# Attention projections in halves over all steps, loads in head order, spare expert blocks handed to small experts

**Profile.** How to read it: one execution, slowest core, us unless ns; L and a number is a source line. 1 busy time by engine, 2 the same in 40 slices (tenths; PEclk the granted TensorE clock), 3 DMA queues, 4 the chain that set the end, 5 groups by cost and what they waited for, 6 DMA issues and landing times.

```text
span 1683.6 us, 43719 instructions; the slowest of 8 cores (1643.6 to 1683.6 us)
## 1 busy us (share of the span) xinstructions
PE 1480.5 (88%) x16473; PEld 1083.9 (64%) x16473; DVE 856.9 (51%) x1498; ACT 630.3 (37%) x1939; POOL 518.7 (31%) x487
## 2 busy tenths in 40 slices
PE   4899899873799997997997999999999789999981
PEld 3676666652677775775775777777767566676650
DVE  1577777766344643343343344444445446456654
ACT  0467777772233332332332233333323223233331
POOL 2033333231232322232222223332344334444331
PEclk9999999975899999999999999999999889999995
DMA  9634532166106779779679777777978998822233
GB/s 168 118 67 110 110 91 52 39 122 117 33 14 133 162 148 185 154 157 185 142 151 175 148 150 151 145 144 142 162 175 199 183 220 174 190 86 81 86 127 112
DMA packets 70265, 223.41 MB, mean 133 GB/s; under 512 B 40176, under 2 KB 40688, under 8 KB 61616
## 3 DMA queue, kind: packets, MB, share of 16 engines
q0 software_dynamic: 59408, 187.37, 57.8%
q1 hardware_dynamic: 10656, 33.25, 5.5%
HBM read 1391.51 MB, written 33.03 MB: 846 GB/s over the span
## 4 chain that ended last, share of the span: by engine, by line
PE 74%; DMA 12%; DVE 4%; issue 4%; ACT 4%; POOL 1%; another core or an unknown queue 0%; DVEq 0%; ACTq 0%; POOLq 0%; SPq 0%
PE ps_h L590 31%; PE ps_y L601 30%; DMA w<-wf,wid 8%; PE ps_f L473 6%; DMA wA<-wq 3%; ACT probs L647 2%; PE ps_f L478 2%; PE ps_t L517 2%; DVE nmax L748 2%; ACT pT L655 1%; PE ps_s L502 1%; PE ps_x L578 1%; PE ps_av L532 1%; DVE hotr L872 0%
## 5 line engine op out<-in xcount | busy, mean ns | idle before, releaser
L687 ACT ACTIVATE hT<-ps_h,b1s 128x128 bf16<-128x128 f32 x1248 | 356.6, 368 | 806.6 <-PE ps_h L590 731.9
L933 DVE TENSOR_TENSOR y_acc<-ps_y,y_acc 128x512 f32<-128x512 f32 x546 | 372.9, 690 | 532.8 <-PE ps_y L601 508.7
L590 PE MATMUL ps_h<-xb,w 128*128 128x128 bf16 x6240 | 396.8, 223 | 66.3 <-DMA w<-wf,wid 54.5
L590 PEld LDWEIGHTS ps_h<-xb,w 128*128 128x128 bf16 x6240 | 376.0, 100 | 109.1 <-issue 75.3
L601 PE MATMUL ps_y<-w,hT 128*128 128x512 bf16 x1560 | 371.4, 381 | 4.2 <-issue 2.9
L449 POOL DMA_INDIRECT w<-wf,wid x190 | 189.7, 998 | 507.1 <-PE ps_y L601 356.1
L590 PEld LDWEIGHTS ps_h<-xb,wA 128*128 128x128 bf16 x3744 | 220.1, 98 | 31.4 <-issue 4.5
L601 PEld LDWEIGHTS ps_y<-w,hT 128*128 128x128 bf16 x1560 | 144.9, 98 | 145.6 <-issue 9.2
L590 PE MATMUL ps_h<-xb,wA 128*128 128x128 bf16 x3744 | 230.1, 220 | 2.7 <-issue 2.5
L601 PE MATMUL ps_y<-wA,hT 128*128 128x512 bf16 x936 | 226.0, 384 | 2.2 <-DVE y_acc L933 1.5
L449 POOL DMA_INDIRECT wA<-wf,wid x114 | 112.8, 990 | 264.6 <-PE ps_y L601 259.7
(11 more groups left out here) (160 smaller groups left out, 854.3 us busy)
## 6 DMA issues: line engine op xcount, KB each, us to landing
yrows<-y_acc SPq DMA_DIRECT2D x39, 512.0 KB
xpre<-xr SPq DMA_DIRECT2D x16, 512.0 KB, 4.4
w<-wf POOLq DMA_DIRECT2D x4, 2048.0 KB
wA<-wf POOLq DMA_DIRECT2D x3, 2048.0 KB
xt_s<-xT POOLq DMA_DIRECT2D x9, 512.0 KB, 5.5
x1rows<-x1b SPq DMA_DIRECT2D x16, 256.0 KB, 2.2
w<-wf,wid POOLq DMA_INDIRECT x190
w<-wf POOLq DMA_DIRECT2D x1, 2304.0 KB
```

Of the source, the lines that this page charges most:

```text
L590: mm = t.matmul(ps_h[n % 2][:, fc, :], slot[s][:, 512 * dc + 128 * fc:512 * dc + 128 * fc + 128], xb[:, b % RX, dc, :], start=(dc == 0), s ...
L687: a = s.activation(out=hT[:, n % 3, fc, :], in_=ps_h[n % 2][:, fc, :], func=AF.Gelu, bias=b1s[:, b % RB, 4 * sl + fc:4 * sl + fc + 1])
L933: v.tensor_tensor(out=acc, in0=ps_y[:, 2 * (n % 2) + dh, :], in1=acc if s else slot[0][:, SLW + 512 * dh:SLW + 512 * dh + 512], op=ALU.add ...
```

**Timings so far.**

- time, median of 3 runs: 1681.8 us (1680.6 to 1849.46)
- profiled execution, its own time: 1685.15 us
- span of the slowest core (core 1): 1683.6 us
- spans of the 8 cores: 1643.6 to 1683.6 us
- PE / DVE / ACT / POOL busy: 88% / 51% / 37% / 31%
- chain that ended last: PE 74%, DMA 12%, DVE 4%, issue 4%, ACT 4%

**Computes.**

```python
# x [2, 8192, 1024], 16 heads of 64, windows of 128 tokens
q, k, v = split(x @ w_qkv)
# each window attends to itself and its two neighbours (384 keys)
scores = einsum(q * scale, k_ctx); attn = softmax(where(valid, scores, -1e9))
x = layernorm(x + attn @ v_ctx)
# 8 experts, the two with the highest gate of each token, 1024 -> 4096 -> 1024
gate_probs = softmax(x @ Wg + bg); topk_probs, topk_idx = top_k(gate_probs, 2)
h = gelu(x @ W1[e] + b1[e]); y = h @ W2[e] + b2[e]
x = layernorm(x + sum over the two experts of weight * y)
```

**Patch.** Three things change. The projection fills are half as wide (one pair of heads, or 256 columns of the values, in place of 512 columns of a bank), so there are twice as many. 18 half fills stand ahead of step 0 where 18 whole ones stood, 18 more are in steps 0 to 3, and the others are put as late as their use allows, at most one or two in a step, up to step 123. The loads of weights ahead of step 0 come in the order in which pairs of heads are used, and the first loads of slots 3, 4, 5 and 7 are issued later. In the ranking, an expert with four blocks or fewer gets one more block, as long as unused ones are left, so that fewer or none are left behind expert 7. The number of blocks stays 39, and the order of the units stays the same.

```diff
--- before.py
+++ after.py
@@ -31,51 +31,52 @@
 RY, RX, RB = 6, 6, 8
 
 
-def first_fill():
+def first_pair(p):
+    return [("k", 0, p, 0), ("k", 1, p, 0), ("q", 0, p, 0)]
+
+
+def first_quarter(r):
+    return [("v", 0, r, 0), ("v", 0, r, 1), ("v", 1, r, 0)]
+
+
+FIRST = first_pair(0) + first_pair(1) + first_quarter(0) + first_quarter(1) + first_pair(2) + first_pair(3)
+EARLY = [first_pair(4), first_pair(5), first_quarter(2) + first_quarter(3), first_pair(6) + first_pair(7)]
+
+
+def due():
 
     out = []
-    for j in range(4):
-        out += [("k", 0, j, 0), ("k", 1, j, 0)]
-    for half in range(2):
-        out += [("v", c, i, half) for c in range(2) for i in range(2)]
-    out += [("q", 0, 0, 0), ("q", 0, 1, 0)]
-    return out
-
-
-def chunk_fill(c):
-    return ([("k", c, j, 0) for j in range(4)] + [("v", c, i, half) for i in range(2) for half in range(2)]
-            + [("q", c, j, 0) for j in range(4)])
+    for c in range(1, NCK):
+        for p in range(8):
+            if c > 1:
+                out.append((16 * (c - 1) + p - 5, "k", c, p, 0))
+            out.append((16 * (c - 1) + 8 + p - 4, "q", c, p, 0))
+        for i in range(1 if c == 1 else 0, 2):
+            out += [(16 * (c - 1) + 8 * i + 2 * r - 3, "v", c, r, i) for r in range(4)]
+    return sorted(out)
 
 
 def step_fill():
 
 
-    steps = [[] for _ in range(NP)]
+    steps = [list(row) for row in EARLY] + [[] for _ in range(NP - len(EARLY))]
+    for at, kind, c, p, i in reversed(due()):
+        while len(steps[at]) >= (2 if at < 16 else 1 + at % 2):
+            at -= 1
+        assert at >= len(EARLY)
+        steps[at].insert(0, (kind, c, p, i))
     for w in range(NW):
-        for kind, at in (("x", 8 * w + 15), ("g", 8 * w + 17)):
+        for kind, at in (("x", 8 * w + 16), ("g", 8 * w + 18)):
             if at < NP:
                 steps[at].append((kind, w, 0, 0))
-    todo = [("q", 0, 2, 0), ("q", 0, 3, 0)] + [("q", 1, j, 0) for j in range(4)]
-    todo += chunk_fill(2)[:4] + chunk_fill(2)[4:]
-    at = 0
-    for item in todo:
-        while len(steps[at]) >= (1 if at < 12 else 2):
-            at += 1
-        steps[at].append(item)
-        if at >= 12:
-            at += 0
-    for c in range(3, NCK):
-        at = 16 * (c - 2)
-        for item in chunk_fill(c):
-            while steps[at]:
-                at += 1
-            steps[at].append(item)
     return steps
 
 
-FIRST = first_fill()
 STEPS = step_fill()
-LAST = [(kind, w, 0, 0) for w in range(NW) for kind, at in (("x", 8 * w + 15), ("g", 8 * w + 17)) if at >= NP]
+LAST = [(kind, w, 0, 0) for w in range(NW) for kind, at in (("x", 8 * w + 16), ("g", 8 * w + 18)) if at >= NP]
 FILL = FIRST + [f for row in STEPS for f in row] + LAST
 FILL_AT = {f: n for n, f in enumerate(FILL)}
 assert len(FILL_AT) == len(FILL)
@@ -242,6 +243,8 @@
     r16 = sb(stk_R, "r16", [128, 8, NW], F32)
     nbt = sb(stk_R, "nbt", [128, 8, 16], F32)
     nb8 = sb(stk_R, "nb8", [128, 4, 8], F32)
+    npad = sb(stk_R, "npad", [128, 3, 8], F32)
+    nfree = sb(stk_R, "nfree", [128, 2], F32)
     posf = sb(stk_R, "posf", [128, 2, NW], F32)
     blki = sb(stk_R, "blki", [128, 2, 32], I32)
     tabs = sb(stk_R, "tabs", [128, NBLK], F32)
@@ -331,20 +334,32 @@
         def x_chunk(c):
             e.dma_start(out=xt_s[:, c % 3].rearrange("p c t -> p (c t)"), in_=xTd[c]).then_inc(xt_in[c % 3], 16)
 
+        def k_weights(j):
+            e.dma_start(out=slot[3][:, 2048 * j:2048 * (j + 1)], in_=wkd[j]).then_inc(wk_in[j], 16)
+
+        def q_weights(j):
+            e.dma_start(out=slot[4][:, 2048 * j:2048 * (j + 1)], in_=wqd[j]).then_inc(wq_in[j], 16)
+
+        def v_weights(half):
+            e.dma_start(out=slot[5][:, 4096 * half:4096 * (half + 1)], in_=wvd[half]).then_inc(wv_in[half], 16)
+
         x_chunk(0)
-        e.dma_start(out=slot[3][:, 0:2048], in_=wkd[0]).then_inc(wk_in[0], 16)
+        k_weights(0)
         x_chunk(1)
-        for j in range(1, 4):
-            e.dma_start(out=slot[3][:, 2048 * j:2048 * (j + 1)], in_=wkd[j]).then_inc(wk_in[j], 16)
+        q_weights(0)
+        v_weights(0)
         e.dma_start(out=cb[:], in_=cbd).then_inc(cb_in, 16)
         e.dma_start(out=mask_s[:].rearrange("p a k -> p (a k)"), in_=maskd).then_inc(mask_in, 16)
+        k_weights(1)
+        q_weights(1)
+        k_weights(2)
+        q_weights(2)
+        v_weights(1)
+        k_weights(3)
+        q_weights(3)
         e.dma_start(out=wg_s[:].rearrange("p c e -> p (c e)"), in_=wgd).then_inc(wg_in, 16)
-        for half in range(2):
-            e.dma_start(out=slot[5][:, 4096 * half:4096 * (half + 1)], in_=wvd[half]).then_inc(wv_in[half], 16)
-        for j in range(4):
-            e.dma_start(out=slot[4][:, 2048 * j:2048 * (j + 1)], in_=wqd[j]).then_inc(wq_in[j], 16)
-            if j == 0:
-                x_chunk(2)
+        x_chunk(2)
+
         def first_expert(s):
             e.dma_start(out=slot[s], in_=wfd[s][0:128, :]).then_inc(w_in[s], 16)
 
@@ -377,12 +392,12 @@
                 x_chunk(c)
             if it in (4, 20, 36, 52):
                 first_expert((0, 1, 2, 6)[it // 16])
-            if it == NP - 16:
-                e.wait_ge(fill_done, max(FILL_AT[f] for f in FILL if f[0] in "kvq") + 1)
-                for s in (3, 4, 5):
-                    first_expert(s)
-        e.wait_ge(sc_done, NP)
-        first_expert(7)
+            if it == NP - 12:
+                e.wait_ge(fill_done, max(FILL_AT[f] for f in FILL if f[0] == "k") + 1)
+                first_expert(3)
+            if it == NP - 5:
+                e.wait_ge(fill_done, max(FILL_AT[f] for f in FILL if f[0] == "q") + 1)
+                first_expert(4)
 
         def rows(b):
 
@@ -435,6 +450,8 @@
 
         rows(0)
         rows(1)
+        e.wait_ge(fill_done, max(FILL_AT[f] for f in FILL if f[0] == "v") + 1)
+        first_expert(5)
         e.wait_ge(wid_done, 1)
         nxt = 2
         for n, (b, s) in enumerate(UNITS):
@@ -442,6 +459,9 @@
                 rows(nxt)
                 nxt += 1
             last_moves(n)
+            if n == 4:
+                e.wait_ge(sc_done, NP)
+                first_expert(7)
             if b + 1 < NBLK:
                 e.wait_ge(y_done, 2 * n + 2)
                 if s == 0:
@@ -466,16 +486,16 @@
                 t.wait_ge(xt_in[c % 3], 16 * (c // 3 + 1))
             if kind in "kq":
                 wt = wk_s if kind == "k" else wq_s
-                t.wait_ge((wk_in if kind == "k" else wq_in)[a], 16)
+                t.wait_ge((wk_in if kind == "k" else wq_in)[a // 2], 16)
                 c0, c1 = (0, 256) if kind == "k" else q_cols(c)
-                for i in range(2):
-                    for dc in range(8):
-                        mm = t.matmul(bank[:, 256 * i:256 * i + c1 - c0], wt[:, a, dc, 128 * i:128 * i + 128],
-                                      xt_s[:, c % 3, dc, c0:c1], start=(dc == 0), stop=(dc == 7))
+                for dc in range(8):
+                    mm = t.matmul(bank[:, 0:c1 - c0], wt[:, a // 2, dc, 128 * (a % 2):128 * (a % 2) + 128],
+                                  xt_s[:, c % 3, dc, c0:c1], start=(dc == 0), stop=(dc == 7))
             elif kind == "v":
-                t.wait_ge(wv_in[half], 16)
+                t.wait_ge(wv_in[a // 2], 16)
                 for dc in range(8):
-                    mm = t.matmul(bank[:], xt_s[:, c % 3, dc, 128 * a:128 * a + 128], wv_s[:, half, dc, :],
+                    mm = t.matmul(bank[:, 0:256], xt_s[:, c % 3, dc, 128 * half:128 * half + 128],
+                                  wv_s[:, a // 2, dc, 256 * (a % 2):256 * (a % 2) + 256],
                                   start=(dc == 0), stop=(dc == 7))
             elif kind == "x":
                 t.wait_ge(x1_done, c + 1)
@@ -483,6 +503,7 @@
                     mm = t.transpose(bank.ap().bitcast(BF16)[:, 128 * dc:128 * dc + 128],
                                      x1b[:, c % 2, 128 * dc:128 * dc + 128], I_b)
             else:
+                t.wait_ge(wg_in, 16)
                 t.wait_ge(fill_kept, FILL_AT["x", c, 0, 0] + 1)
                 for dc in range(8):
                     mm = t.matmul(bank[:, 0:8], x1T[:, dc, :], wg_s[:, dc, :], start=(dc == 0), stop=(dc == 7))
@@ -491,7 +512,7 @@
         def scores(n):
             w, p = n // 8, n % 8
             c, i = (w + 1) // 2, (w + 1) % 2
-            t.wait_ge(fill_kept, max(FILL_AT["k", (w + 2) // 2, p // 2, 0], FILL_AT["q", c, p // 2, 0]) + 1)
+            t.wait_ge(fill_kept, max(FILL_AT["k", (w + 2) // 2, p, 0], FILL_AT["q", c, p, 0]) + 1)
             if n >= 2:
                 t.wait_ge(exp_done, 2 * (n - 2) + 2)
             edge = w in (0, NW - 1)
@@ -521,10 +542,10 @@
         def values(n):
             w, p = n // 8, n % 8
             t.wait_ge(pt_kept, n + 1)
-            if n % 4 == 0:
-                if n:
-                    t.wait_ge(nrm_done, n // 4)
-                t.wait_ge(fill_kept, FILL_AT["v", (w + 2) // 2, (w + 2) % 2, p // 4] + 1)
```

(33 more changed lines are left out.)

**Predicted.** TensorE was taken to set the end in most of both stages, and DMA to bound the start. Experts, attention spreading, earlier start and ranking: 1681.8 - 42 - 19 - 3 + 2 = 1620 us, range 1592 to 1655 us, 8 times in 10.

**After the run.** Change in run time: -2.5%.

The changed kernel takes 1638.7 us (median of 5 runs, 1636.5 to 1659.6) against 1685.2 us before, now also the median of 5 runs: ratio 0.9748, 95% interval 0.9707 to 0.9788. That is 46.5 us less, where 62 us less than 1681.8 us was forecast. Medians are over all runs of a kernel, while ratios and intervals leave out the slow ones, in which the cores of a die ran longer; where the two differ, the ratio counts.

The account below looks back on a forecast made before the run.

Parts of the forecast that it names:

- The 42 us for the hand-out: Expert stage: unused blocks moved to small experts stretch intervals short of load time; about 42 us back.
- the 110 us: Core 1's expert stage: time lost to waits for weights, 50.5 us by themselves, and what follows them, a lower clock.
- The 22 us for attention: Attention stage: 19 us back from evenly spread projections and 3 us from the earlier start.
- The 3 us for the earlier start: Start of attention, bound by DMA: step 0 some 14 us earlier, neighbours then wait for remaining weights; 3 us counted.
- The 19 us for evenly spread projections: Attention: steps go from about 2.65 us on average to 2.5 us; 128 x 0.15 = 19 us back.
- The low clock at the end of attention (0.60): Last attention steps, without fills: run at 0.60, ACT busy 14.7 of 20 us; PE at full clock with fills.
- The ranking: Ranking, between attention and experts: gets about 2 us longer.
- The feared collision: End of experts: last loads fall among gathers of finished tokens; costs 40 us, with low clock 60, ending near 1685 us.

Follow-up runs that it names:

- hand-out alone: The kernel before with only the added ranking lines that give unused blocks to experts of four blocks or fewer; 1656.6 us against 1684.6, ratio 0.9842.
- the attention part alone: The changed kernel without the ranking lines that give unused blocks to small experts, attention and load changes kept; 1682.8 us against 1684.6, ratio 0.9973.

**Why the prediction was right, and where it was not.**

**The outcome.** The kernel became 46.5 us faster (1685.2 to 1638.7 us; ratio 0.9748, 0.9707 to 0.9788). The forecast was 1620 us, 62 us less, with a range of 1592 to 1655 us: the direction and the range hold, the middle was 19 us too low.

**The main cause is the fifth block of the small experts.** With the hand-out alone the kernel took 1656.6 us against 1684.6 (ratio 0.9842). Before, an expert of four blocks was done before the next expert's weights had come, and PE waited: 54.5 us in all on core 1, 73.0 us on core 6. With the change every core has seven experts of five blocks and one of four, and between 800 and 1200 us no core waits for weights; PE of core 6 is busy for 398 of these 400 us in place of 370, at a clock of 1.00 in place of 0.97. With the hand-out alone the waits fell by 24.9 us in the mean of the cores, and the expert stage by 26.8 us. That it is the small experts, and not DMA's idle time behind the last one, was shown by giving the unused blocks to experts that had five: 1678.7 us, ratio 0.9982, where the same kernel without any hand-out has 0.9973.

**The 42 us for the hand-out were the gain of the slowest cores, not of the kernel.** The step said "a third to a half of the 110 us back, about 42 us" and read this from core 1. Core 1's expert stage did shrink by 42.6 us with the hand-out alone and core 6's by 38.6 us, but the mean of the eight cores shrank by 26.8 us, and the time, which is that of the slowest core, by 27 us (the interval allows 15 to 38). Cores 1 and 6 had most to gain and stopped being the slowest; the others then set the end. The 110 us themselves were some 7 us too many: the experts' last matmuls start at 1647.9 us on core 1, not near 1,655.

**The 22 us for attention were 16.5 us (ranking began at 388.7 us and not 405.2, in the mean of the cores), and both terms were mis-sized.** The lead over the kernel before, read from the transposes of the probabilities (mean of the eight cores), shows where it arose:

| at the transposes of step | before | after | lead |
|---|---|---|---|
| 0 | 62.4 us | 47.0 us | 15.4 us |
| 4 | 73.8 us | 68.5 us | 5.2 us |
| 16 | 109.8 us | 98.2 us | 11.6 us |
| 112 | 351.8 us | 336.7 us | 15.1 us |
| 127 | 390.0 us | 372.9 us | 17.1 us |

**The 3 us for the earlier start were 5 us, for another reason than the one given.** The step said that step 0 comes 14 us earlier, but that "its neighbours then wait for the remaining weights", which would take 11 of them. The start came 15.4 us earlier and the next four steps took 10.2 of these back, but PE didn't wait for weights there: on core 1 it was busy for 21.6 of the 22 us from 46 to 68 us, 17.6 of them with the 18 half projections that had been moved into steps 0 to 3. With the old order of loads put back, step 0 began at 65.4 us on core 1 in place of 41.7, ranking at 409.1 in place of 389.0 us, and the kernel took 1663.6 us: a late start isn't made good later.

**The 19 us for evenly spread projections were 12 us.** The step took 2.65 us for the mean length of a step and expected 2.5 us from spreading, over all 128. By the transposes the mean was 2.58 us before, and it is 2.57 us after: the steps aren't alike. Steps 4 to 15, where the kernel before does 28 half projections' worth and the changed one 19, went from 3.00 to 2.47 us each, 6.4 us in all. The 96 steps after them have 144 halves in both kernels, merely spread, and went from 2.52 to 2.48 us, 3.5 us in all. Steps 112 to 127 have 17 halves where they had none and even so went from 2.54 to 2.41 us, 2.0 us in all. With the old order of loads and the new fills, steps 4 to 127 were 10.9 us shorter than before the change, so this part doesn't come from the order of the loads.

The low clock at the end of attention (0.60) was read as time lost, and it costs little: with all projections done early, steps 112 to 127 take 2.53 us each at a mean clock of 0.69 on core 1 (0.57 from 360 to 380 us), where with projections in them, at a clock of 1.00, they take 2.41. There the chain of waits goes through maxima, exponentials, copies and transposes one after the other. The same chain before the change, on core 1 at 362 us:

```profile
362.31 0.96 DVE nmax L748
...
363.88 0.76 ACT probs L647 x3
364.64 0.70 ACT pT L655
365.34 0.14 issue
365.47 0.80 PE ps_t L517 x6
366.27 0.32 PE ps_av L532 x6
366.59 0.43 PE ps_s L502 x2
367.03 0.34 PE ps_s L507 x2
...
367.52 0.97 DVE nmax L748
```

Once around is 5.2 us from maxima to maxima, and two steps share it: 2.6 us a step. The Trainium skill's page "TensorE: Matmul & The Clock Gate" (section "What's actually happening") has the array at 1.2 GHz by default and at 2.4 GHz when busy; this trace agrees, with 1.00 while the projections run and 0.60, a mean of the two levels, in steps that have none.

**What spreading is for.** It makes room. The changed kernel does 18 half projections ahead of step 0 where 18 whole ones stood, and takes work out of steps 4 to 15, because later steps hold it at no cost that shows. Packed three to a step up to step 15 it costs: steps 4 to 15 take 47.0 us in place of 29.6, ranking begins 20.6 us later in the mean of the cores, and the kernel takes 1668.2 us.

**Missed: the later first loads give back 6.5 us of what attention gains.** The prediction had no term for the loads of slots 5 and 7, which the change issues among the first units. They are 2 MB each, and GpSimd's queue also carries the loads of the next block, which move nothing while the expert stays the same but must be signalled before a unit starts. Behind the 2 MB such a load came in 13.8 us, where it takes 2.1 us by itself, and PE waited up to 5.6 us at a time on core 1, up to 7.7 us on core 4. DMA in the meantime had been nearly idle while tokens were ranked (share 0.06 from 380 to 400 us). With both loads issued when attention ends, the waits for weights up to 490 us fell from 11.0 to 4.5 us a core, and the kernel took 1634.7 us (ratio 0.9680, 0.9646 to 0.9713). That interval touches the one of the changed kernel; the expert stage, without cores 2 and 3, took 1165.7 us in place of 1177.4, and the mean of the eight cores' spans was 6.5 us shorter, as much as the waits. It is also most of the reason why the attention part alone, with the hand-out left out, measured a ratio of only 0.9973 (4.5 us) although its first unit started 15.7 us earlier: its waits up to 490 us are 10.2 us, and were 4.1 before the change. The Trainium skill's page "DMA: Bandwidth & Descriptors" (section "Two DMAs through the same engine are not ordered") says that within one queue of one DMA engine descriptors start in order; the 13.8 us of a load without bytes agree with it.

**The ranking** got longer: from the first rank matmul to the first unit 22.7 us before and 25.0 us after, in the mean of the cores. The forecast had 2 us. With the hand-out alone it is 24.3 us, so the added operations account for 1.5 us of the 2.2.

**The feared collision** of the last experts' loads with the gathers of finished tokens didn't come: from 1280 to 1340 us core 1's PE is busy for 55 us in place of 49, at a DMA share of 0.91 in place of 0.95. Some waits stay there. From 1200 us on core 6 waited 31.8 us for weights before and waits 36.0 us after, and these are most of the waits that are left. Whether the gathers or the last experts' own loads cause them wasn't tried.

**The two parts add up in the mean of the cores.** The ratios of the two parts alone multiply to 0.9842 x 0.9973 = 0.9815, and together they give 0.9748; the intervals overlap. The time is that of the slowest of eight cores and moves with whichever that is. The mean of the eight spans, over the runs behind each ratio, is steadier (the kernel before has 1660.2 and 1660.4 us in two sets of runs):

| kernel | mean of the cores | core 1 |
|---|---|---|
| before | 1660.2 us | 1680.3 us |
| hand-out alone | 1639.3 us | 1643.4 us |
| attention and loads alone | 1652.8 us | 1676.1 us |
| both (the changed kernel) | 1629.8 us | 1635.0 us |

The parts gain 20.9 and 7.4 us, and both together 30.4 us, so nothing shows that they help each other. The time gained more, 46.5 us, because the slowest core had most to gain: core 1 gained 45.3 us. The forecast was read from core 1 alone, and that it lies no further off is owed to this core being the slowest before the change and nearly the slowest after it.

**What stays open.** The attention part alone starts its units 15.7 us earlier, loses 6.1 us of that to longer waits for weights, and gains 7.4 us in the mean of the cores, so some 2 us are unexplained. And whether the round of waits or PE's own work sets the pace of the steps with projections wasn't separated; both are near 2.5 us.

**What to carry to other kernels.**

Work that is a fixed number of blocks anyway can be used as time for loads: put the padding where a load isn't covered, and count for each group whether its compute covers the next group's load. Before spending work on evening out a stage, take the pace of a step in several stretches and not as a mean; here a chain of dependent steps lost little at a low clock (2.53 us a step at 0.69, 2.41 us at 1.00). Where the slowest of several cores is the time, read a gain from all cores, since the one that gains most stops being the slowest. And where a queue carries both large loads and empty ones that something waits for, issue the large ones while nothing is waiting behind them.

**What the runs showed of the hardware that was not expected.**

- A load that moves no bytes isn't free in a queue: it landed after 2.1 us by itself, and after 13.8 us behind a load of 2 MB.
- A low granted clock of TensorE changed the length of an attention step by little: 2.53 us at a mean clock of 0.69 against 2.41 us at 1.00 in steps 112 to 127, though at a clock of 0.57 the 48 transposes of 20 us took 5.67 us in place of 3.98.
- A wait for weights is paired with a lower clock: from 800 to 1200 us core 6 had 29.9 us of waits and a mean clock of 0.97, and without the waits 1.00.
